# Turning the pair products by 32x32 blocks on VectorE instead of through DRAM

**Trace summary.** How to read it: one execution, slowest core, us unless ns; L and a number is a source line. 1 busy time by engine, 2 the same in 40 slices (tenths; PEclk the granted TensorE clock), 3 DMA queues, 4 the chain that set the end, 5 groups by cost and what they waited for, 6 DMA issues and landing times.

```text
span 632.3 us, 17060 instructions
## 1 busy us (share of the span) xinstructions
PE 522.8 (83%) x6867; PEld 414.2 (66%) x6867; DVE 370.8 (59%) x845; ACT 283.9 (45%) x774; POOL 400.9 (63%) x425
## 2 busy tenths in 40 slices
PE   3767653849589989979899959997999699999877
PEld 3764542638377877767587738785778577867665
DVE  5533391745738676738486826684577647774510
ACT  0511141434536555535466525554455446555422
POOL 6777777777777777777777777777777774000000
PEclk9857775878879999979899969998999899999999
DMA  6716173483756778666758673869386936463310
GB/s 187 224 27 133 28 145 33 91 141 44 160 59 134 106 133 110 140 79 132 102 114 119 137 97 46 181 82 160 45 174 63 186 46 145 58 155 61 41 35 2
DMA packets 146955, 65.66 MB, mean 104 GB/s; under 512 B 131309, under 2 KB 132333, under 8 KB 146877
## 3 DMA queue, kind: packets, MB, share of 16 engines
q1 hardware_dynamic: 133566, 50.92, 40.9%
q0 software_dynamic: 13312, 13.66, 16.6%
HBM read 41.99 MB, written 22.55 MB: 102 GB/s over the span
## 4 chain that ended last, share of the span: by engine, by line
POOL 59%; issue 20%; PE 11%; DMA 7%; ACT 2%; DVE 1%; SPq 0%; ACTq 0%; DVEq 0%
POOL e_sb L406 59%; PE pW L627 3%; DMA z_dram<-zs 3%; DMA zb<-z_dram 2%; DMA e_sb<-tbl,idx_all 1%; PE pY L581 1%; PE pM L562 1%; PE pA L664 1%; PE pZ L497 1%; PE pA L522 1%; PE pA L700 1%; DMA idx_all<-ids 1%; PE pA L535 1%; PE pA L601 0%; PE pY L575 0%
## 5 line engine op out<-in xcount | busy, mean ns | idle before, releaser
L406 POOL DMA_INDIRECT e_sb<-tbl,idx_all x416 | 399.9, 961 | 129.1 <-issue 126.4
L1229 DVE TENSOR_REDUCE ssq<-sq 128x16 f32<-128x512 f32 x128 | 81.9, 681 | 52.9 <-ACT sq L926 51.0
L926 ACT ACTIVATE sq<-pY 128x512 f32<-128x512 f32 x128 | 69.5, 595 | 53.0 <-PE pY L581 53.0
L1242 DVE TENSOR_TENSOR T<-pY,rstd 128x512 f32<-128x512 f32 x128 | 88.5, 692 | 4.4
L522 PE MATMUL pA<-ident,e_sb 128*128 128x128 f32 x208 | 38.4, 335 | 56.6 <-DMA e_sb<-tbl,idx_all 56.6
L562 PE MATMUL pM<-mixw,en_sb 104*128 104x128 f32 x512 | 75.0, 293 | 2.7 <-DMA en_sb<-e_dram 2.7
L562 PEld LDWEIGHTS pM<-mixw,en_sb 104*128 104x128 f32 x512 | 68.5, 204 | 12.4 <-issue 7.5
L522 PEld LDWEIGHTS pA<-ident,e_sb 128*128 128x128 f32 x208 | 30.7, 174 | 64.3 <-DMA e_sb<-tbl,idx_all 60.9
L497 PE MATMUL pZ<-T 128*32 128x34 f32 x4096 | 60.2, 201 | 14.2 <-DVE T L1242 14.0
L581 PE MATMUL pY<-m_sb,lhs 64*128 64x256 f32 x512 | 70.7, 391 | 0.0
L497 PEld LDWEIGHTS pZ<-T 128*32 128x32 f32 x4096 | 45.7, 112 | 37.6 <-DVE T L1242 20.3
(11 more groups left out here) (162 smaller groups left out, 673.4 us busy)
## 6 DMA issues: line engine op xcount, KB each, us to landing
e_dram<-es_sb SPq DMA_DIRECT2D x32, 416.0 KB
en_sb<-e_dram SPq DMA_DIRECT2D x32, 416.0 KB
z_dram<-zs SPq DMA_DIRECT2D x32, 272.0 KB
zb<-z_dram SPq DMA_DIRECT2D x16, 544.0 KB
e_sb<-tbl,idx_all POOLq DMA_INDIRECT x416, 2.5
dt_all<-dT SPq DMA_DIRECT2D x2, 1024.0 KB, 5.3
wl<-WlT SPq DMA_DIRECT2D x1, 1024.0 KB
w<-W SPq DMA_DIRECT2D x2, 512.0 KB
```

What stands on the lines that cost most here:

```text
L406: pool.indirect_dma_start(out=e_sb[v][:, n * D:(n + 1) * D], out_offset=None, in_=tables[n], in_offset=bass.IndirectOffsetOnAxis(ap=idx_al ...
L926: nc.scalar.activation(sq[:, h, :], pY[:, h, :], ACT.Square).then_inc(sq_ready, 1)
L1229: V.tensor_reduce(ssq[:, h, :], sq[:, h, :].rearrange("e (b p) -> e b p", p=P), X, ALU.add)\
L1242: V.tensor_tensor(T[:, GC * c + h:GC * (c + 1):2, :, 0:P], pY[:, h, :].rearrange("e (k j p) -> e k j p", j=J, p=P), rstd2[:, h, :].rearran ...
```

**Timings so far.**

| what | value |
|---|---|
| median time, 3 runs | 630.61 us |
| time of the profiled execution | 633.99 us |
| its span on the core | 632.3 us |
| TensorE busy | 522.8 us (83%) |
| GpSimd busy, all with gathers' issue but 1 us | 400.9 us (63%), 425 instructions |
| VectorE busy | 370.8 us (59%) |
| last gather instruction starts | 530.0 us |
| gather, median from issue to landing | 2.5 us |
| mean granted TensorE clock, 0.908 of full speed | 0.91 from 500 to 538 us, 1.00 from 538 to 609 us |
| TensorE busy from 200 to 330, 330 to 460 and 460 to 540 us | 119.66, 116.55 and 73.84 us |
| TensorE busy from 538 to 597 us | 55.88 us of 59 |
| hardware DMA queue | 133,566 packets, 50.92 MB |

**Reference program.**

```python
e = jnp.stack([tbl_0[ids[:, 0]], ..., tbl_25[ids[:, 25]]], axis=1)      # 2048 x 26 x 64
x = layer_norm(dense_t @ Wd.T, gd, bd)
y = layer_norm(jnp.einsum('bnd,ed->bne', e, Ws), gs, bs)
y = jnp.einsum('bne,pn->bep', y, Wsi)
y = layer_norm(y, gsi, bsi)
y = jnp.swapaxes(y, 1, 2)                                                # 32 rows of 128
T = jnp.concatenate([x[:, None, :], y], axis=1)
Z = jnp.einsum('bnd,bmd->bnm', T, T)
Zflat = Z[:, TRIL_I, TRIL_J]                                             # 528 pairs
z = layer_norm(Zflat @ Wl.T, gl, bl) * mask                              # first 384 columns kept
h = jnp.concatenate([z, dense_t], axis=1)
h = jnp.maximum(h @ W_top1 + b_top1, 0.0)
h = jnp.maximum(h @ W_top2 + b_top2, 0.0)
y = h @ W_top3
```

**Modification.** The stores of zs to DRAM and the load of zb are gone, with their semaphores and the DRAM buffer. In their place VectorE turns zs into zb with one 32x32 block transpose per tile, 128x1088 elements, placed after its second chunk of the following tile. zb is now a single buffer with the sample's 34 columns outermost. For a block turn to give whole samples per partition, the sample on partition 32 j + g is the one with place j in group g: the scaled rows are stored to DRAM in the order (g, j), from es_sb partitions in the order (j, g), and read back in that order; rows and sizes of those transfers stay. The packing into cz reads the same values at other strides.

```diff
-        zb = [sb(f"zb{v}", [TB, P, W34]) for v in range(2)]
+        zb = sb("zb", [TB, W34, P])
...
-            def z_store(tz, w, h):
...
-                sp.wait_ge(zs_ready, 4 * (2 * tz + h + 1))
-                sp.sem_inc(sp_step, 1)
-                half = slice(G // 2 * h, G // 2 * (h + 1))
-                sp.dma_start(z_dram[bass.ds(tz, 1)].rearrange("o g j p q -> (o j p) g q")[:, half, :],
-                             zs[w][:, half, :]).then_inc(zs_stored[w], 16)
...
             def tile(i, u):
                 t = 2 * i + u
                 v = 1 - u
-                if exists(t - 1):
-                    z_store(t - 1, v, 1)
-                    sp.wait_ge(zs_stored[v], 32 * (i + u))
...
-                    sp.dma_start(zb[v][:, :, :],
-                                 z_dram[bass.ds(t - 1, 1)].rearrange("o g j p q -> (o g j) p q"))\
-                      .then_inc(zb_loaded[v], 16)
                 if exists(t + 1):
...
-                        sp.dma_start(e_dram[bass.ds(t + 1, 1)].rearrange("o (b n) d -> (o b) n d", n=NS)[:, half, :],
+                        sp.dma_start(e_dram[t + 1].rearrange("g j n d -> j g n d")[:, :, half, :],
                                      es_sb[:, half, :]).then_inc(es_stored[v], 16)
...
                         sp.dma_start(en_sb[v][:, half, :],
-                                     e_dram[bass.ds(t + 1, 1)].rearrange("o (g k) d -> (o k) g d", k=JN)[:, half, :])\
+                                     e_dram[t + 1].rearrange("g j n d -> (j n) g d")[:, half, :])\
                             .then_inc(en_loaded[v][h], 16)
-                if exists(t):
-                    z_store(t, u, 0)
...
-                         x_all[:, bass.ds(TB * t + 32 * c, 32)].rearrange("e (g j) -> e g j", j=J))\
+                         x_all[:, TB * t:TB * (t + 1)].rearrange("e (j g) -> e g j", j=J)[:, GC * c:GC * (c + 1), :])\
                         .then_inc(xcol_ready, 1)
...
-                        act.wait_ge(zb_loaded[v], 16 * (i + u))
+                        act.wait_ge(zb_ready, t)
...
-                        copy(cz[:, 0:256].rearrange("b (r c) -> b r c", c=16), zb[v][:, 16:32, 0:16])\
+                        copy(cz[:, 0:256].rearrange("b (r c) -> b r c", c=16), zb[:, 16:32, 0:16])\
                             .then_inc(cz_act, 1)
...
+                def z_turn():
+
+                    if not exists(t - 1):
+                        return
+                    dve.wait_ge(zs_ready, 8 * t)
+                    if later(t - 1):
+                        dve.wait_ge(cz_act, 2 * (t - 1))
+                    V.transpose(zb[:, :, :], zs[v][:, :, :].rearrange("k g q -> k q g")).then_inc(zb_ready, 1)
+
                 def compact():
 
                     if not exists(t - 1):
                         return
-                    dve.wait_ge(zb_loaded[v], 16 * (i + u))
+                    dve.wait_ge(zb_ready, t)
...
-                    V.tensor_copy(cz[:, 512:512 + P], zb[v][:, :, P + 1]).then_inc(cz_dve, 1)
+                    V.tensor_copy(cz[:, 512:512 + P], zb[:, P + 1, :]).then_inc(cz_dve, 1)
...
+                    if c == 1:
+                        z_turn()
                     if c == 2:
                         compact()
```

More of the change, by code:

```diff
@@ L64, in build @@
 def build(nc, ids, tables, dT, WdT, gd, bd, Ws, gs, bs, WsiT, gsi, bsi, WlT, glc, blc,
-          W1, b1c, W2, b2c, W3c, selT, sel, isx, parts, y_out, e_dram, z_dram):
+          W1, b1c, W2, b2c, W3c, selT, sel, isx, parts, y_out, e_dram):
     fp32 = mybir.dt.float32
@@ L225, in build @@
         zs_ready = sem("zs_ready")
-        zs_stored = [sem(f"zs_stored{v}") for v in range(2)]
-        zb_loaded = [sem(f"zb_loaded{v}") for v in range(2)]
+        zb_ready = sem("zb_ready")
         cz_dve = sem("cz_dve")
@@ L270, in tiles, with rects @@
             tile(NT // 2 + 1, 0)
[L272 to L276, removed]
+        def rects(size):
+            base = zb[:, 0:1, 0:1]
+            free = [[2 * size * (P + 1), P // (2 * size)]] + ([[P, size], [1, size]] if size > 1 else [])
+            return bass.AP(tensor=base.tensor, offset=base.offset + size * P, ap=[base.ap[0]] + free)
         early_dmas = [
@@ L815, in z_copy @@
                         return
-                    if c1 == 0 and f == 0 and later(32 * i):
-                        act.wait_ge(zs_stored[w], 32 * i)
+                    if c1 == 0 and f == 0 and later(tz - 1):
+                        act.wait_ge(zb_ready, tz - 1)
                     act.wait_ge(z_full, 8 * tz + 2 * c1 + f + 1)
@@ L932, in tile @@
                     if c == 2 and exists(t - 1):
-                        act.wait_ge(zb_loaded[v], 16 * (i + u))
+                        act.wait_ge(zb_ready, t)
                         if later(t - 1):
                             act.wait_ge(pair_full, t - 1)
-                        copy(cz[:, 0:256].rearrange("b (r c) -> b r c", c=16), zb[v][:, 16:32, 0:16])\
+                        copy(cz[:, 0:256].rearrange("b (r c) -> b r c", c=16), zb[:, 16:32, 0:16])\
                             .then_inc(cz_act, 1)
-                        copy(cz[:, 256:384].rearrange("b (s r c) -> b s r c", r=8, c=8), rects(v, 8))\
+                        copy(cz[:, 256:384].rearrange("b (s r c) -> b s r c", r=8, c=8), rects(8))\
                             .then_inc(cz_act, 1)
@@ L1174, in compact @@
                         return
-                    dve.wait_ge(zb_loaded[v], 16 * (i + u))
+                    dve.wait_ge(zb_ready, t)
                     if later(t - 1):
                         dve.wait_ge(pair_full, t - 1)
-                    V.tensor_copy(cz[:, 384:448].rearrange("b (s r c) -> b s r c", r=4, c=4), rects(v, 4))\
+                    V.tensor_copy(cz[:, 384:448].rearrange("b (s r c) -> b s r c", r=4, c=4), rects(4))\
                         .then_inc(cz_dve, 1)
-                    V.tensor_copy(cz[:, 448:480].rearrange("b (s r c) -> b s r c", r=2, c=2), rects(v, 2))\
+                    V.tensor_copy(cz[:, 448:480].rearrange("b (s r c) -> b s r c", r=2, c=2), rects(2))\
                         .then_inc(cz_dve, 1)
-                    V.tensor_copy(cz[:, 480:496], rects(v, 1)).then_inc(cz_dve, 1)
-                    V.tensor_copy(cz[:, 496:512], zb[v][:, 0:16, P]).then_inc(cz_dve, 1)
-                    V.tensor_copy(cz[:, 512 + N_EXT:512 + K4], zb[v][:, 16:32, P]).then_inc(cz_dve, 1)
-                    V.tensor_copy(cz[:, 512:512 + P], zb[v][:, :, P + 1]).then_inc(cz_dve, 1)
+                    V.tensor_copy(cz[:, 480:496], rects(1)).then_inc(cz_dve, 1)
+                    V.tensor_copy(cz[:, 496:512], zb[:, P, 0:16]).then_inc(cz_dve, 1)
+                    V.tensor_copy(cz[:, 512 + N_EXT:512 + K4], zb[:, P, 16:32]).then_inc(cz_dve, 1)
+                    V.tensor_copy(cz[:, 512:512 + P], zb[:, P + 1, :]).then_inc(cz_dve, 1)
                     V.tensor_copy(cz[:, 512 + P:512 + P + 1], sx_all[:, bass.ds(t - 1, 1)]).then_inc(cz_dve, 1)
@@ L1355 @@
     y = nc.dram_tensor("y", (B, 1), mybir.dt.float32, kind="ExternalOutput").ap()
-    e_dram = nc.dram_tensor("e_dram", (NT, TB * NS, D), mybir.dt.float32, kind="Internal").ap()
-    z_dram = nc.dram_tensor("z_dram", (NT, G, J, P, W34), mybir.dt.float32, kind="Internal").ap()
-    build(nc, tables=tables, y_out=y, e_dram=e_dram, z_dram=z_dram, **aps)
+    e_dram = nc.dram_tensor("e_dram", (NT, G, J, NS, D), mybir.dt.float32, kind="Internal").ap()
+    build(nc, tables=tables, y_out=y, e_dram=e_dram, **aps)
     r = run(nc, [arrays], core_ids=[0])
```

**Effect.** Run time went up by 15.1%.

The kernel became slower: 728.45 us in the median of four runs (723.37 to 730.51) against 631.34 us for the kernel before (four runs), a ratio of 1.151 with a 95% interval of 1.142 to 1.160. The profiled execution took 728.7 us, its span is 727.0 us.

The account below looks back on a forecast made before the run. GpSimd's gathers were taken to pace the kernel until about 531 us, so gains come only near the end: 630.6 - 3.5 (tile 14's landing) - 2.4 (last pairs) - 0.5 (tiles 13 and 14's trips) + 0.5 (turn) = 624.7 us, range 619.0 to 631.5.

Parts of the forecast that it names:

- the sentence on the other side: Late tiles: VectorE's turn over twice as slow and a worse-spread store make TensorE wait, about 638 us; slower given 0.09.
- That the gathers set the pace, and the change touches none of it: Until about 531 us GpSimd's gathers pace the kernel, 399.9 us busy plus 129.1 between; no gather starts earlier.
- The landing of tile 14's gather: Near the end: landing falls from 7.07 us to 3 to 4 without the zs stores; TensorE reaches tile 15 3 to 4 us sooner.
- The cap on this gain: Tile 15's own gather, issued by 531.4 us, can't land before about 534, limiting the tile 14 gain to 4 us.
- the sum's 3.5 us: The amount subtracted in the forecast for TensorE reaching tile 15's rows sooner, after tile 14's earlier landing.
- The turn's price: VectorE's turn: estimated 1.5 us per tile, free while gathers pace, holding T back 0.5 us in all in the last two tiles.
- The last pairs' trip through DRAM: At the end: 6.96 + 3.48 us on the chain, mostly under other TensorE work, so removal gives back about 2.4 us.

**Why the prediction failed.**

**The main cause.** The store of scaled rows to DRAM was rewritten with 4 as its outermost dimension, and with that it runs on about a quarter of the DMA engines: a DMA share of 0.29 while it runs, the gathers included, against 0.85 before, and a wait of 10.8 us a tile (172.5 us over 16) against 3.8. In the traces' DMA records one of its packets of 3,328 bytes takes 131 ns in the median in both kernels, but at most 6 are under way at once, where before up to 21 were. Store, load of the rows to be mixed (en_sb), mixing, T, and the next tile's scaling follow each other, so a longer store makes the loop longer than the gathers: 39.4 us a tile against about 33. With this store alone put into the kernel before, it took 734.5 us; with its old order put back into the changed kernel, 637.9; with the same addresses written by four stores of 32 rows each in place of one, 638.4.

The Trainium skill states this on the page "DMA: Bandwidth & Descriptors", section "Why a DMA increments its semaphore by 16 and not by 1": a transfer takes the largest number of engines up to 16 that divides the outermost dimension of both of its access patterns. By that rule 4 here is four engines of 16, and 32 or 128 is all of them. The share, the packets under way and the four stores of 32 rows agree. So do the counts of the hardware queue: 64,830 packets in the changed kernel, 65,214 with the store's old order and 66,750 with four stores in place of each, which is 12 and 60 more for each of the 32 slow stores, as one packet for each engine would give (16 - 4, and 4 x 16 - 4). Which engines ran was not seen.

**The step that failed.** The prediction's sum has no term for the store's new order: rows and sizes stay, so it was taken as a renumbering and put at nothing, where the old order put back into the changed kernel gave 90 us. It had a place only in the sentence on the other side: "the reordered store of scaled rows spreads worse over the DMA engines", with 638 us. That sentence names the mechanism that the runs showed, but prices it in the last tiles alone. The store sets the pace of most tiles (GpSimd waits for a buffer in 11 of the 16): the last gather starts at 601.0 us instead of 530.0, which is 71 us, and from there to the end it takes 126.0 us instead of 102.3, another 24. Together they are the 94.7 us between the two spans.

**That the gathers set the pace, and the change touches none of it.** This was read from the kernel before, where the gathers waited on nothing but issue. It holds only as long as the loop through store and load stays under the gathers' 33 us. In the changed kernel GpSimd waits 78.1 us for the scaling to free its buffers; with the store's old order put back it waits on issue alone again, 126.5 us.

**The landing of tile 14's gather: the cause was misread.** The last gather of tile 14 took 7.07 us from issue to landing. The prediction put this down to the half store of the pair products that is due at that time, and let TensorE reach tile 15's rows 3 to 4 us sooner without it. In the run without that store, with the scaled rows in four stores and the turn cut to one column, the landing is about as long (the chain: start us, us, what), and TensorE reaches tile 15's rows at 538.3 us, against 537.9 before:

```profile
497.99 6.68 DMA e_sb<-tbl,idx_all
...
504.72 1.33 PE pA L497 x5
```

What shares the engines with it is the load of the rows to be mixed. The DMA queue in order of time, and the DMA share, in that run:

```profile
496.41 1.63 SPq L353 DMA_DIRECT2D en_sb<-e_dram  x2
```

```profile
498.00:500.00 2.00, 0.00 (x0) 0.00 (x0) 1.93 (x5) 0.68 (x4) 1.70 (x2) 1.00 1.05 184
500.00:502.00 2.00, 0.00 (x0) 0.00 (x0) 0.36 (x1) 0.00 (x0) 1.39 (x3) 1.00 1.09 145
502.00:504.00 2.00, 0.00 (x0) 0.00 (x0) 0.00 (x0) 0.00 (x0) 1.62 (x2) 0.61 1.05 145
504.00:506.00 2.00, 1.28 (x6) 1.28 (x7) 0.00 (x0) 0.12 (x1) 1.46 (x2) 0.50 0.13 29
```

The engines are full from 498 to 504 us, after that load's issue at 496.41 us, with no store of pairs in the program. The queue's order of time in the kernel before shows the same load issued at 496.36 us, ahead of the store of pairs at 498.04. With four stores and the whole turn between the halves, tile 14's last gather, at 501.72 us, is ahead of the load, at 502.74, and TensorE has its rows at 504.24 without a wait; there it is tile 15's last gather that follows a load, and it lands 6.74 us later. That the load causes the late landing is read from this order and was not tried alone; that it comes without the store of pairs is shown. The cap on this gain, a landing of tile 15's own gather at 534 us, was also late: 2.5 us count from the start of the last gather, at 530.0 us, which gives 532.5; the sum's 3.5 us does not hang on it.

**The turn's price.** The turn on VectorE was estimated at 1.5 us a tile from the making of T and measured 2.22 us. It was taken to cost 0.5 us in all. Where it stands, between the halves of the scaling, it cost about 7 us once the store was mended: 638.4 us, against 632.3 with the whole turn behind the scaling and 631.6 with one column of 34 (ratios to the kernel before, each measured beside it, 1.011, 1.000 and 0.997).

**What held.** The last pairs' trip through DRAM was put at about 2.4 us, as the rest of it lies under other TensorE work. In the changed kernel with the store's old order, where the trip is gone, the pairs (the second line) follow the work ahead of them at once, and the 2.35 us of idle before them are gone; its chain:

```profile
611.74 0.67 PE pY L653 x6
612.41 0.55 PE pA L575 x5
```

In all, little came of removing the trips of the pairs: with four stores in place of each slow one, the kernel with the turn cut to one column has a ratio to the kernel before of 0.997 (0.994 to 0.999), some 2 us, and with the whole turn, behind the scaling, it takes 632.3 us, as the one before (0.9998, 0.9967 to 1.0028).

**What to carry to other kernels.**

When a change only renumbers rows, look at the outermost dimension of each transfer that it rewrites, not only at bytes and row sizes: 128 rows written as 4 by 32 are another transfer. An engine that waits for nothing shows who sets the pace now, not how much slack the next loop has; add up that loop (store, load, and the work between) before calling a longer transfer free. And a long landing is ascribed to a transfer only after the queue's order of time shows what was issued just ahead of it.

**What the runs showed of the hardware.**

A 32x32 block turn of 128x1088 fp32 elements, read at a stride of 34, takes 2.22 us, or 2.04 ns an element, where VectorE's making of T from PSUM takes 692 ns for 512, 1.35 ns an element.

The issue of a gather on GpSimd takes 0.94 us in the median, and as much in the one shown beside VectorE's turn, but 1.40 us in the one shown beside the scaling, whose operands both lie in SBUF; with the turn between the halves of the scaling, 19 of the 48 gathers that overlap a scaling take more than 1.2 us. The Trainium skill, page "SBUF — State Buffer", section "SBUF: two separate sides", has a lock on the ports that VectorE and GpSimd share, held for a whole instruction, and names a VectorE instruction with two inputs in SBUF against one of GpSimd that reads SBUF. The longer gathers agree with it, but no run here took the scaling away.
